# A graph network on one core: the order in which ScalarE takes the nodes' three scaled products in the first message layer

**Profiler page.** The page is one execution under the profiler, slowest core; times in us unless marked ns, Lnnn a source line. Parts: engine busy times, 40 slices in busy tenths (PEclk is TensorE's granted clock), DMA queues, the critical chain, the costliest instruction groups (busy, mean ns, idle before and its releaser), DMA issues. The chain is left out here.

```text
span 8363.1 us, 128408 instructions
## 1 busy us (share of the span) xinstructions
PE 5867.7 (70%) x31522; PEld 3980.9 (48%) x31522; DVE 4759.4 (57%) x9305; ACT 2469.0 (30%) x5342; POOL 5459.9 (65%) x5169
## 2 busy tenths in 40 slices
PE   0476003886777778888867777877997997899644
PEld 0254002665555544333435555556776665555433
DVE  3656752663444446666657777763442333999544
ACT  0244000111111135555535555442221222222232
POOL 0477777776777758888877666635564554555477
PEclk9999555667888879999988889888998998999655
DMA  3254221333444445555545655547776776655343
GB/s 154 70 170 157 63 63 29 76 75 69 89 92 90 90 87 110 104 110 104 110 92 159 155 152 158 152 121 151 186 188 131 176 177 138 149 145 144 101 126 106
DMA packets 793262, 1006.92 MB, mean 120 GB/s; under 512 B 210755, under 2 KB 422851, under 8 KB 792863
## 3 DMA queue, kind: packets, MB, share of 16 engines
q1 hardware_dynamic: 577322, 829.04, 30.9%
q0 software_dynamic: 208480, 148.00, 18.1%
q10 hardware_dynamic: 7316, 28.33, 0.8%
HBM read 640.09 MB, written 364.69 MB: 120 GB/s over the span
## 5 line engine op out<-in xcount | busy, mean ns | idle before, releaser
L715 POOL DMA_INDIRECT Z<-A,mapI x1960 | 1951.7, 996 | 1040.9 <-PE bank L1838 513.0
L745 POOL DMA_INDIRECT A<-sums,tgtI x392 | 644.1, 1643 | 151.7 <-issue 117.9
L689 POOL DMA_INDIRECT big<-pay,hI x392 | 378.2, 965 | 421.0 <-DVEq L893 291.1
L1838 PEld LDWEIGHTS bank<-ident,Z 128*128 128x128 f32 x3136 | 488.7, 223 | 236.7 <-issue 236.7
L715 POOL DMA_INDIRECT Z<-A,srcI x392 | 430.5, 1098 | 246.7 <-DVE sR L1255 146.2
L1012 DVE TENSOR_TENSOR aux<-wide,coef 128x512 f32<-128x512 f32 x392 | 252.2, 685 | 515.8 <-PE wide L1816 515.8
L1885 PE MATMUL bank<-ident,big 128*64 128x128 f32 x784 | 104.2, 416 | 615.6 <-DMA big<-XC,srcI 613.5
L697 POOL DMA_INDIRECT XC<-slotF,mapI x392 | 424.9, 1084 | 141.8 <-issue 127.6
L715 POOL DMA_INDIRECT Z<-A,slotF x392 | 407.4, 1039 | 119.4 <-issue 119.4
L1838 PE MATMUL bank<-ident,Z 128*128 128x128 f32 x3136 | 482.8, 305 | 0.0
L1836 PE MATMUL bank<-cin,wna 128*128 128x512 f32 x588 | 348.9, 677 | 183.8 <-DMA Z<-A,mapI 63.4
(11 more groups left out here) (360 smaller groups left out, 14870.8 us busy)
## 6 DMA issues: line engine op xcount, KB each, us to landing
rows<-lrow SPq DMA_DIRECT2D x392, 256.0 KB
A<-sums SPq DMA_DIRECT2D x588, 128.0 KB
Z<-A SPq DMA_DIRECT2D x588, 128.0 KB, 3.8
Z<-A,mapI POOLq DMA_INDIRECT x1960
XC<-big SPq DMA_DIRECT2D x97, 260.0 KB
A<-coef ACTq DMA_DIRECT2D x1, 25088.0 KB
X1s<-hout SPq DMA_DIRECT2D x98, 256.0 KB
rows<-srow SPq DMA_DIRECT2D x98, 256.0 KB
```

The source lines that it names most:

```text
L689: pool.indirect_dma_start(out=pg[:, t, :, :].rearrange("p e f -> p (e f)"), out_offset=None, in_=pay[:, :], in_offset=bass.IndirectOffsetO ...
L715: pool.indirect_dma_start(out=dst(k), out_offset=None, in_=table, in_offset=bass.IndirectOffsetOnAxis(ap=index[:, n * G + k:n * G + k + 1] ...
L745: pool.indirect_dma_start(out=A3[:, :], out_offset=bass.IndirectOffsetOnAxis(ap=tgtI[:, m * G + k:m * G + k + 1], axis=0), in_=sums[m % 4] ...
L1838: ins = te.matmul(col(ps, k), col(Z[g.r].rearrange("p h k d -> p (h k d)"), k), ident[:, :], start=False, stop=k == G - 1)
```

**Starting point.**

| | before |
|---|---|
| time, median of 3 runs | 8375.12 us (8360.38 to 8396.82) |
| the profiled execution's own time | 8364.76 us |
| its span | 8363.1 us |
| first message layer, first to last of its 98 copies on L1598 | 4363.2 to 5598.1 us |
| busy in 5000 to 5250 us: PE, DVE, ACT, POOL | 191.42, 189.50, 127.58, 169.78 us |
| granted clock of TensorE in that stretch | 0.91 |

**Task.**

```python
def _gnn_layer(nf, traj, src, dst, We, be, Wn, bn):
    ef = jnp.concatenate([nf[src], nf[dst], traj[:, None]], axis=-1)
    msg = jax.nn.leaky_relu(ef @ We.T + be, negative_slope=0.01)
    red = jax.ops.segment_sum(msg, dst, num_segments=nf.shape[0])
    h = jnp.concatenate([nf, red], axis=-1)
    return jax.nn.leaky_relu(h @ Wn.T + bn, negative_slope=0.01)
...
for We, be, Wn, bn in params:          # three layers
    h = _gnn_layer(h, traj, src, dst, We, be, Wn, bn)
...
x = _layernorm(x + _L2_gnn_ref(x, edge_weight, src, dst, ...), axis=-1)
```

**Change tried.** In ScalarE's stream of the pass "M0" three instructions move up: eased3 from behind the copy `moved` to ahead of it; n_eased2 from behind the square and root of `now` to ahead of them; and eased from behind the root n_rooted to ahead of it. Nothing else changes.

```diff
-                        if m: ...moved
-                        if j3: ...eased3
+                        if j3:
+                            after("z3_made", j3.n + 1)
+                            after("leaky3", j3.n)
+                            sig(sc.activation(neased[2], bank[7], ACT.Identity, bias=bns[2][:, :], scale=SLOPE), "eased3")
                         if m:
                             after("turned", m.n + 1)
                             free("kept", m)
                             after("hid_made", m.n - 3)
                             sig(sc.copy(hout[m.r], bank[0]), "moved")
...
+                        if j2:
+                            after("z2_made", j2.n + 1)
+                            after("leaky2", j2.n)
+                            sig(sc.activation(neased[1], bank[7], ACT.Identity, bias=bns[1][:, :], scale=SLOPE), "n_eased2")
                         if now:
                             after("n_s_made", now.n + 1)
                             after("n_sq_summed", now.n)
                             sig(sc.activation(nsq, nsum, ACT.Square), "n_squared")
                             root(now, 8)
-                        if j2: ...n_eased2
                         if m:
                             after("more_turned", m.n + 1)
                             after("z_made", m.n - 1)
                             sig(sc.copy(nT[m.r % 2], bank[6]), "more_moved")
+                            after("z_made", m.n + 1)
+                            after("leaky", m.n)
+                            sig(sc.activation(neased[0], bank[7], ACT.Identity, bias=bns[0][:, :], scale=SLOPE), "eased")
                         if now:
                             after("n_sq_summed", now.n + 1)
                             after("n_inverted", now.n)
                             sig(sc.activation(nstd[:, :], nvs[:, :], ACT.Sqrt, bias=epst[:, :], scale=1.0 / D), "n_rooted")
                         if m:
-                            ...eased
                             after("hid_made", m.n + 1)
```

More of the change, by code:

```diff
@@ L1598, in do @@
                             sig(sc.copy(hout[m.r], bank[0]), "moved")
[L1599 to L1602, removed]
                         if now:
@@ L1625, in do @@
                             root(now, 8)
[L1626 to L1629, removed]
                         if m:
@@ L1638, in do @@
                         if m:
-                            after("z_made", m.n + 1)
-                            after("leaky", m.n)
-                            sig(sc.activation(neased[0], bank[7], ACT.Identity, bias=bns[0][:, :], scale=SLOPE), "eased")
                             after("hid_made", m.n + 1)
```

**Effect.** Faster: a run takes 2.4% less time than it did.

The changed kernel takes 8177.1 us (median of 4 runs, 8165.97 to 8201.81), the kernel before, run beside it, 8384.99 us: a ratio of 0.9758, 95% interval 0.9733 to 0.9783, 208 us less. The profiled execution of the changed kernel took 8186.02 us, with a span of 8184.3 us, and a granted TensorE clock of 0.848 over the whole against 0.833 before.

What follows compares the result with a forecast made beforehand. VectorE's waits set the step; after the change a chain of products near 11.3 us, 0.4 us above GpSimd's gathers, was to bound it. 98 x 1.4 = 137 us; 8375 - 137 = 8238, say 8235 us, range 8175 to 8315 us.

Steps and rivals of the forecast that it cites:

- VectorE sets the pace: First message layer, 98 steps of 12.73 us: VectorE sets the step, waiting 2.9 us a step for the three moved products.
- the three waits should mostly close: VectorE's waits for the three scaled products in the first message layer: 2.9 us a step at best, 98 times, 281 us.
- GpSimd's eight gathers need 10.9 us a step: First message layer: 12.7 - 1.8 = 10.9 us a step for GpSimd, so a step cannot fall much more than 1.8 us.
- The chain of products and scaled copies: First message layer: product, scaled copy, maximum, three times round per step, estimated to hold the step near 11.3 us.
- low-clock stretches lengthen it: First message layer: stretches at the lower TensorE clock lengthen the loop of products; no separate size given.
- The gain, 1.4 us a step, 137 us: First message layer: what is left of the closed waits after the bounds, 98 x 1.4 = 137 us.
- the forecast's own limit of 176 us: First message layer: GpSimd's gathers let a step fall by not much more than 1.8 us, 176 us in all.
- The way to a slower kernel: ScalarE's delayed edges' copy, square and root add about 0.7 us a step, 8445 us; slower by over 0.5%: chance 0.03.

**Why the prediction was right, and which of its terms were wrong in size.**

The main cause of the outcome: ScalarE took each of the nodes' three scaled products behind work that was not ready or not urgent, and VectorE, which sets the pace, waited for it 278.9 us over the 98 steps of the first message layer. The change cut that to 14.3 us. The step fell from 12.67 to 10.43 us, and the kernel from 8384.99 to 8177.1 us, a ratio of 0.9758. Moving each scaled copy alone gave 99 us (layer 3), 133 us (layer 2) and 83 us (layer 1).

- **VectorE sets the pace, and the three waits should mostly close, 281 us at best.** Right. They closed by 264.6 us. The kernel before with three of its eight gathers a step left out kept its time (ratio 0.9992), so nothing on GpSimd's side held it. The Trainium skill, "Perfetto Trace Analysis", section "Tensor Engine Instruction (MATMUL, LD_WEIGHTS)", says that ScalarE, VectorE and GpSimd are strictly first in, first out; the trace agrees: in one step of the kernel before, ScalarE sat idle at a copy of transposes until 4793.34 us, while the layer-3 product behind it in its stream had been ready since 4792.31 us.
- **Not all of it can come, as GpSimd's eight gathers need 10.9 us a step.** Right in kind: the gathers are the bound after the change, and with three of them left out the changed kernel falls on to 8113.9 us. Wrong in size: they need 10.41 us, and a step fell by 2.24 us, past the 1.8 us (176 us in all) that the forecast gave as about the most it could. The 10.9 was a difference, the step less GpSimd's mean wait in one stretch. Busy and issue time of the gathers themselves, before the change, make (422.6 + 400.6 + 95.8 + 117.3) us / 769 gathers, times eight, 10.78 us, and after it 10.41 us, because the gathers' mean fell from 1,070 to 997 ns.
- **The chain of products and scaled copies holds the step near 11.3 us, and low-clock stretches lengthen it.** This is the step that failed. The 11.3 us, which set the forecast, was an estimate that no row gave. With three gathers fewer the changed kernel ran steps of 9.96 us with the whole chain in them, so the chain needs no more than that. The low-clock stretches, which were said to lengthen it, went away instead: in 4500 to 5300 us the granted clock was 0.88 before and 1.00 after. Before, about one step in four took 13.6 to 14.0 us in place of 12.2 to 12.6 us, because the lower level fell on the layer-3 product (2.04 us in place of 1.10) and the transposes behind it, both ahead of the late copy.
- **The gain, 1.4 us a step, 137 us.** Right in direction, too small in size: 2.24 us a step were measured, 217 us over the stage. By the waits, it is the 2.85 us a step that VectorE waited, less 0.15 us that stayed and 0.54 us more of waiting for gathered rows (100.7 - 48.0 = 52.7 us over 98 steps): 2.16 us, 212 us in all. The forecast time of 8235 us (range 8175 to 8315 us) was 58 us too long. The measured time lies only 2 us inside the range, at a gain above the forecast's own limit of 176 us, so that it lies inside is partly luck. The direction, and the closing of the three waits as its cause, are not.
- **The way to a slower kernel, the moved copies delaying the square, the root and the edges' products.** It did not come. With the layer-3 copy alone moved, the other waits stayed at 94.1 and 93.5 us. A small cost of that kind showed with the layer-1 copy alone: 19.6 us of new wait for another product.

One share of the gain was not in the forecast at all. With the layer-2 copy alone moved, VectorE's wait for the untouched layer-3 copy fell from 92.4 to 55.1 us, and the granted clock rose to 1.00. Before the change, 24 of the 97 waits for the layer-3 copy followed a product at the lower level and took 1.96 us in the mean, against 0.62 us for the others, 32 us more in all. So most of these 37 us came from TensorE at its lower clock, and went when it waited less. The Trainium skill, "TensorE: Matmul & The Clock Gate", section "Part 1: The HAM clock gate (the "warmup" mystery)", says that "the default state is throttled, and activity releases the throttle"; the traces agree in direction, with TensorE idle 1.8 us in the mean before the layer-1 product in the kernel before (125.1 us, 70 times, from 4500 to 5400 us) and 0.9 us after (76.2 us, 84 times).

The parts do not add: 99, 133 and 83 us make 315 us, the full change gave 208 us. The layer-3 wait's drop of some 37 us is in each of them and can come only once, and the gathers cut the rest: with the layer-2 and layer-1 copies moved and the layer-3 one left, the ratio was 0.9752, as good as all three.

Two things stay open. Why a gather takes 997 ns in the mean after and 1,070 ns before, with a median near 945 ns in both, was not tested. It matters: at the median of 0.944 us and the mean issue time of 0.305 us eight gathers would need 9.99 us, hardly more than the 9.96 us that the loop of products ran in, and in the changed kernel with three gathers fewer the mean was 952 ns. By this estimate it is the longer entries that keep the step at 10.43 us. And in the profiled pair the last gathered product of the later layers (L1838) came 181 us earlier, where the stage had ended 211 us earlier (L1255); since the medians differ by 208 us, this is taken for the spread between executions, not shown.

**What to carry to other kernels.**

An engine with one ordered stream should take a product that the pace-setting engine waits for as soon as it is made, ahead of instructions whose own inputs come later; the profile shows the case as two idle times in one step, the slow engine waiting for the late one and the late one waiting for something else just before. Cap the gain by the next bound, and take that from the busy and issue time of its own instructions, not from a difference of the step and a mean wait; even so it can move, as here from 10.78 us before the change to 10.41 us after. Let a loop cap the gain only where rows give its length: the 11.3 us here had none, and the loop ran in 9.96 us. When several such waits are closed, measure how far the first ones get: here two of three moves brought all that could be measured.

**What the runs showed of the hardware that was not expected.**

- Closing waits of VectorE lifted TensorE's granted clock in the stage from 0.88 to 1.00 with the layer-3 or the layer-2 copy alone moved and to 0.94 with the layer-1 one, while taking three gathers away from the kernel before left it at 0.88. An estimate of the cost of low-clock stretches read before such a change is an estimate of something that may vanish with it.
- GpSimd's gather entry ends well before its rows can be used. In one step of the changed kernel the last of the four gathers for the edges' targets ended at 5006.70 us, and VectorE's instruction that was released by its landing started at 5010.04 us, 3.3 us later. The Trainium skill, "Perfetto Trace Analysis", section "DMA Instruction — SWDGE (GPSIMD)", says that such an entry ends when the descriptors have been generated, not when the data have moved; the trace agrees. The step is still held by the pace of the gathers, 10.41 us for eight, and not by this delay: GpSimd waits for nothing but the issue time between them.
- With the gathers as the bound, single steps, from start to start of VectorE's first instruction, scatter: 9.6 to 11.9 us for most of them after the change, while with three gathers left out they repeat at 9.8 to 10.2 us.
